# At the end of the program the last group's norms go ahead of the older group's, and VectorE sums the experts of the last two tiles

## The chip, the cores and the metric

The kernel runs on one core of a Trainium2 chip. The metric is the device time of one execution in microseconds. The engines are TensorE (PE in the rows; its weight loads are PEld), VectorE (DVE), ScalarE (ACT), GpSimd (POOL) and SyncE (SP, which issues the DMAs). Each runs its own queue of instructions in order, and they are tied together by semaphores alone.

## What is computed

The input is 4 sequences of 1024 tokens with 128 channels. One layer with its norms behind the blocks:

```
x = layernorm(x + attention(x))      # RMS norm, 16 heads of 64, segments of 64 tokens + 16 memory keys
x = layernorm(x + moe(x))

moe(x):  p = softmax(x @ gate_w + gate_b)            # 8 experts
         w = p * (p >= 0.1);  w = w / sum(w)
         sum over e of w[:, e] * (x @ expert_w[e] + expert_b[e])
```

All data are float32 at the interface. A layernorm needs per token a mean and a variance, then the reciprocal root of the variance, then (x - mean) * root.

## The kernel before

The tokens are cut into 8 groups of 512 (128 positions of each of the 4 sequences). A group has 4 tiles of 128 tokens, and 8 jobs of attention (2 halves of the heads by 4 tiles). The loops run over groups and jobs; the mixture of experts and both layernorms of a group run in the loop steps of the group after it. Behind the loops stands a tail, written out by hand, for what is left: the last two tiles of group 6 (`GROUPS - 2`, called the older group) and all of group 7 (`GROUPS - 1`, the last group). The order of each engine's queue in the tail is its order in the code. The diff touches the tail alone.

Layernorms work on halves of a group, b = 0 and 1, two tiles each. On VectorE `add_residual`, `statistics1` and `mean1` make the sum and its mean and variance (`bn_stats`, then `bn_aggr`); GpSimd's `rstd` adds eps and takes the power -0.5 (L412, L415); `layernorm1` on VectorE (L694) writes x1. TensorE transposes x1 (L980), ScalarE rounds it (L533), VectorE makes the rest of the split (`split_x1T`, L700), and TensorE multiplies by the gate (`gate`, L990 to L992) and by the experts (`experts`, L1001 to L1004). The logits get their bias on VectorE (L708), ScalarE takes the exponentials, and VectorE makes the weights in seven small steps (`gate_weights`, k = 0 to 6: `grec`, `gprob`, `gsel`, `wsum`, `wsafe`, `wrec`, `gw`).

The expert outputs come in halves of four experts, j = 0 to 7 for the four tiles (tile t has j = 2t and 2t + 1). `weigh` multiplies the first half by its weights in one instruction into z (L757) and adds the second half to it, an expert at a time (L764). z has two buffers, by t % 2, and four partial sums in each. GpSimd's `add_experts` adds these up (L441: four to two, L443: two to one) and adds x1 (L445), which gives r2 and increments `r2_done`. `statistics2`, `mean2`, `rstd2` and `layernorm2` (L774, L779, L412 and L415, L786) norm that, and SyncE stores half a group (L393).

Two waits matter for the order. x1 has one buffer per tile for all groups, so a new x1 waits until the old one was read by `add_experts`; and the last product of attention stands ahead of the transposes of x1 in TensorE's queue:

```
# layernorm1(group, b), VectorE
dve.wait_ge(rs1_done, 2 * group + b + 1)
wait(dve, r2_done, 4 * (group - 1) + 2 * b + 2)
# the tail of TensorE
attend(LAST - 1, JOBS - 1)
transpose_x1(GROUPS - 1, 0, LAST)
last_experts(GROUPS - 2, 7)
project_out(LAST - 1, JOBS - 1)
gate(GROUPS - 1, 0, LAST)
```

Of the kernel before, what the change touches and what calls it, by code (L numbers as in the profile page):

```python
# [8 lines left out]
ALU = mybir.AluOpType  # L9
# [8 lines left out]
GROUPS = SEQ // P  # L18
# [21 lines left out]
def post_norm_layer(nc, x, norm_w, wqk, wv, pmk, pmv, w_out, gate_w, expert_w, row_bias, expert_bias, cos, sin, mask,  # L40
                    ident, ident_bf, pick, out):
    ctx = ExitStack()
    with ctx:
        def sb(name, shape, dt=F32):
            return ctx.enter_context(nc.sbuf_tensor(name, shape, dt))

        def sem(name):
            return ctx.enter_context(nc.semaphore(name))
# [66 lines left out]
        x1 = sb("x1", [P, TILES, DIM])  # L115
# [13 lines left out]
        z = sb("z", [P, 2, PAIRS, DIM])  # L129
        r2_x2 = sb("r2_x2", [P, 2, TILES, DIM])  # L130
        r2, x2 = r2_x2[:, 0, :, :], r2_x2[:, 1, :, :]
        exp_raw = r2_x2[:, :, :, :].rearrange("p a t d -> p (a t d)")
        st2 = sb("st2", [P, TILES, 6])
# [86 lines left out]
        moe_ready = sem("moe_ready")  # L220
        z_done = sem("z_done")
        tree = sem("tree")
        r2_done = sem("r2_done")
        st2_done = sem("st2_done")
        mv2_done = sem("mv2_done")
# [14 lines left out]
        def wait(eng, s, count):  # L240

            if not isinstance(count, int) or count > 0:
                eng.wait_ge(s, count)
# [60 lines left out]
        def run(eng, step, first=2):  # L304

            for g in range(-1, first):
                for u in range(JOBS):
                    step(g, u)
            if first < GROUPS - 1:
                with eng.Fori(first, GROUPS - 1) as g:  # L310
                    for u in range(JOBS):
                        step(g, u)
            for u in range(JOBS):
                step(GROUPS - 1, u)
# [89 lines left out]
        def _(pool):  # L404
# [23 lines left out]
            def rstd1(group, b):  # L428

                rstd(b, mv1, ve1, rs1, mv1_done, ve1_done, rs1_done, 2 * group + b + 1)  # L430

            def rstd2(group, b):

                rstd(b, mv2, ve2, rs2, mv2_done, ve2_done, rs2_done, 2 * group + b + 1)

            def add_experts(group, t):

                tile = 4 * group + t
                part = z[:, t % 2, :, :]
                pool.wait_ge(z_done, 2 * (tile + 1))  # L440
                pool.tensor_tensor(part[:, 0:2, :], part[:, 0:2, :], part[:, 2:4, :], ALU.add).then_inc(tree, 1)  # L441
                pool.wait_ge(tree, 2 * tile + 1)
                pool.tensor_tensor(part[:, 0, :], part[:, 0, :], part[:, 1, :], ALU.add).then_inc(tree, 1)  # L443
                pool.wait_ge(tree, 2 * tile + 2)
                pool.tensor_tensor(r2[:, t, :], part[:, 0, :], x1[:, t, :], ALU.add).then_inc(r2_done, 1)  # L445
# [49 lines left out]
                    add_experts(half(g, u)[0], half(g, u)[1] // 2)  # L495

            run(pool, step)
            rstd2(GROUPS - 2, 0)
            add_experts(GROUPS - 2, 2)
            rstd1(GROUPS - 1, 0)  # L500
            add_experts(GROUPS - 2, 3)
            rstd1(GROUPS - 1, 1)
            rstd2(GROUPS - 2, 1)
            for b in range(2):
                for t in (2 * b, 2 * b + 1):
                    add_experts(GROUPS - 1, t)
                rstd2(GROUPS - 1, b)

        @block.scalar
# [106 lines left out]
        def _(dve):  # L616
# [67 lines left out]
            def mean1(group, b):  # L684
                for t in (2 * b, 2 * b + 1):
                    nc.vector.bn_aggr(mv1[:, t, :], st1[:, t, :]).then_inc(mv1_done, 1)

            def layernorm1(group, b):

                for t in (2 * b, 2 * b + 1):  # L690
                    if t % 2 == 0:
                        dve.wait_ge(rs1_done, 2 * group + b + 1)
                        wait(dve, r2_done, 4 * (group - 1) + 2 * b + 2)
                    nc.vector.tensor_scalar(x1[:, t, :], r1[:, t, :], mv1[:, t, 0:1], rs1[:, t:t + 1], ALU.subtract,  # L694
                                            ALU.mult).then_inc(x1_done, 1)

            def split_x1T(group, b):

                dve.wait_ge(x1_rounded, 2 * group + b + 1)
                nc.vector.tensor_tensor(x1T_lo[:, 2 * b:2 * b + 2, :].rearrange("p t q -> p (t q)"), ps_x1T,  # L700
                                        x1T_hi[:, 2 * b:2 * b + 2, :].rearrange("p t q -> p (t q)").bitcast(F32),
                                        ALU.subtract).then_inc(x1_split, 1)
# [12 lines left out]
            def gate_weights(group, b, k):  # L715

                count = 2 * group + b + 1
                if k == 0:
                    dve.wait_ge(gexp_done, 2 * count)
                    nc.vector.reciprocal(grec[:, :], gsum[:, :]).then_inc(grec_done, 1)  # L720
                if k == 1:
                    dve.wait_ge(grec_done, count)
                    nc.vector.tensor_tensor(gprob[:, :, :], gexp[:, :, :],
                                            grec[:, :].unsqueeze(2).to_broadcast([P, 2, EXPERTS]), ALU.mult
                                            ).then_inc(gprob_done, 1)
                if k == 2:
                    dve.wait_ge(gprob_done, count)
                    nc.vector.scalar_tensor_tensor(gsel[:, :, :], gprob[:, :, :], THRESHOLD, gprob[:, :, :],
                                                   ALU.is_ge, ALU.mult).then_inc(gsel_done, 1)
                if k == 3:  # L730
                    dve.wait_ge(gsel_done, count)
                    nc.vector.tensor_reduce(wsum[:, :], gsel[:, :, :], AX.X, ALU.add).then_inc(wsum_done, 1)
                if k == 4:
                    dve.wait_ge(wsum_done, count)
                    nc.vector.scalar_tensor_tensor(wsafe[:, :], wsum[:, :], 0.0, wsum[:, :], ALU.is_equal, ALU.add
                                                   ).then_inc(wsafe_done, 1)
                if k == 5:
                    dve.wait_ge(wsafe_done, count)
                    nc.vector.reciprocal(wrec[:, :], wsafe[:, :]).then_inc(wrec_done, 1)
                if k == 6:  # L740
                    dve.wait_ge(wrec_done, count)
                    nc.vector.tensor_tensor(gw[:, 2 * b:2 * b + 2, :], gsel[:, :, :],
                                            wrec[:, :].unsqueeze(2).to_broadcast([P, 2, EXPERTS]), ALU.mult
                                            ).then_inc(gw_done, 1)
# [25 lines left out]
            def statistics2(group, b):  # L770

                for t in (2 * b, 2 * b + 1):
                    dve.wait_ge(r2_done, 4 * group + t + 1)
                    last = nc.vector.bn_stats(st2[:, t, :], r2[:, t, :])  # L774
                last.then_inc(st2_done, 1)
# [5 lines left out]
            def layernorm2(group, b):  # L781

                dve.wait_ge(rs2_done, 2 * group + b + 1)
                wait(dve, stored[b], 16 * group)
                for t in (2 * b, 2 * b + 1):
                    nc.vector.tensor_scalar(x2[:, t, :], r2[:, t, :], mv2[:, t, 0:1], rs2[:, t:t + 1], ALU.subtract,  # L786
                                            ALU.mult).then_inc(x2_done, 1)
# [99 lines left out]
            def weigh_half(group, j):  # L887

                for e in range(PAIRS):
                    weigh(group, j, e)  # L890

            weigh_half(GROUPS - 2, 4)
            add_residual(GROUPS - 1, 0)
            statistics2(GROUPS - 2, 0)
# [3 lines left out]
            dve.wait_ge(st1_done, 2 * (GROUPS - 1) + 1)  # L898
            mean1(GROUPS - 1, 0)
            weigh_half(GROUPS - 2, 5)  # L900
            layernorm2(GROUPS - 2, 0)
            layernorm1(GROUPS - 1, 0)
            weigh_half(GROUPS - 2, 6)
            split_x1T(GROUPS - 1, 0)
            add_residual(GROUPS - 1, 1)
# [5 lines left out]
            for k in range(7):  # L911
                if 0 < k < PAIRS:
                    weigh(GROUPS - 2, 7, k)
                gate_weights(GROUPS - 1, 0, k)
            weigh_half(GROUPS - 1, 0)
            layernorm1(GROUPS - 1, 1)
            weigh(GROUPS - 1, 1, 0)
            statistics2(GROUPS - 2, 1)
            weigh(GROUPS - 1, 1, 1)
            split_x1T(GROUPS - 1, 1)  # L920
            weigh(GROUPS - 1, 1, 2)
            dve.wait_ge(st2_done, 2 * (GROUPS - 2) + 2)
            mean2(GROUPS - 2, 1)
# [8 lines left out]
            weigh_half(GROUPS - 1, 4)  # L932
            weigh_half(GROUPS - 1, 5)
            statistics2(GROUPS - 1, 0)
            weigh_half(GROUPS - 1, 6)
            dve.wait_ge(st2_done, 2 * (GROUPS - 1) + 1)
            mean2(GROUPS - 1, 0)
            weigh_half(GROUPS - 1, 7)
            layernorm2(GROUPS - 1, 0)
            statistics2(GROUPS - 1, 1)  # L940
            dve.wait_ge(st2_done, 2 * (GROUPS - 1) + 2)
            mean2(GROUPS - 1, 1)
            layernorm2(GROUPS - 1, 1)
# [307 lines left out]
```

## Time and profile before

| | |
|---|---|
| time, median of 3 runs | 532.02 us (531.08 to 532.46) |
| profiled execution, its time | 533.29 us |
| its span, first to last instruction | 531.5 us |
| TensorE busy (weight loads) | 473.0 us, 89% (387.2 us, 73%) |
| VectorE busy | 385.0 us, 72% |
| ScalarE busy | 371.6 us, 70% |
| GpSimd busy | 358.9 us, 68% |
| mean granted clock of TensorE | 0.973 |

The span is that of one profiled execution; the time includes what lies around it. Busy shares are over the whole span, while the change concerns the last 35 us of it, so these are read instruction by instruction. Times in the rows are microseconds from the start of the span. A row of the timeline gives start and duration, the engine, the line of the kernel, the operation, what it writes and reads with its shape, how many instructions are merged (x2), and in brackets how long the engine was idle before and whose end released it.

### The profile page before, as it was taken

How to read it: one execution, taken by the hardware profiler on the slowest of the kernel's cores; microseconds unless marked ns; L12 is line 12 of the kernel's file. 1: busy time of each engine (PE TensorE's matmuls, PEld its weight loads, DVE VectorE, ACT ScalarE, POOL GpSimd, SP SyncE). 2: the span in 40 equal slices, each digit the busy share in tenths (PEclk: the TensorE clock that was granted, in tenths of full speed). 3: DMA queues.
4: the chain of work that ended last, by engine and by line, in shares of the span. 5: the costliest groups of instructions: out<-in, count | busy, mean ns of one | idle time of the engine just before them, and what ended most of it. 6: DMA issues, size and time to landing. Idle time of an engine off the chain costs nothing.

```text
span 531.5 us, 17822 instructions
## 1 busy us (share of the span) xinstructions
PE 473.0 (89%) x6320; PEld 387.2 (73%) x6320; DVE 385.0 (72%) x950; ACT 371.6 (70%) x1635; POOL 358.9 (68%) x457
## 2 busy tenths in 40 slices
PE   1847888989999999999999999999999999889771
PEld 0534676768887888788887888888878888677651
DVE  4944597756786877778786878787777878754575
ACT  4357766888778877877788777877787777677210
POOL 2636646576768777867778786977787787744444
PEclk9988989999999999999999999999999999999976
DMA  7244532424334333333333333333333332310001
GB/s 211 72 102 126 129 99 65 109 73 108 80 79 104 106 80 89 94 91 96 96 99 78 105 84 87 99 106 86 83 102 82 104 94 71 84 52 12 12 1 30
DMA packets 104186, 46.22 MB, mean 87 GB/s; under 512 B 76496, under 2 KB 95440, under 8 KB 104112
## 3 DMA queue, kind: packets, MB, share of 16 engines
q1 hardware_dynamic: 104112, 45.19, 33.0%
q8 instruction: 51, 0.84, 0.7%
q14 instruction: 23, 0.19, 0.1%
HBM read 9.77 MB, written 2.10 MB: 22 GB/s over the span
## 4 chain that ended last, share of the span: by engine, by line
PE 48%; DVE 15%; POOL 10%; ACT 8%; issue 7%; DMA 5%; SPq 5%; POOLq 0%; DVEq 0%; ACTq 0%
PE ps_o L1040 7%; PE ps_p L1030 6%; DVE prod L808 5%; ACT prob L572 5%; SPq L385 5%; PE ps_t L1015 4%; PE ps_s L1074 4%; PE ps_qk L970 3%; PE ps_qk L972 3%; PE ps_qk L971 3%; POOL roped L481 3%; POOL roped L487 3%; DMA x_in<-in_x 2%; DMA qT<-roped 2%; DVE z L764 2%
## 5 line engine op out<-in xcount | busy, mean ns | idle before, releaser
L808 DVE TENSOR_TENSOR prod<-ps_qk,angle 128x512 f32<-128x512 f32 x248 | 156.5, 682 | 20.6 <-PE ps_qk L972 19.7
L572 ACT ACTIVATE prob<-ps_s,neg_max 128x80 f32<-128x80 f32 x512 | 160.1, 351 | 4.0 <-DVE neg_max L833 4.0
L481 POOL TENSOR_TENSOR roped<-prod 128x512 f32<-128x512 f32 x64 | 82.2, 1284 | 96.8 <-DVE prod L808 96.8
L587 ACT COPY values<-ps_v 64x256 f32<-64x256 f32 x256 | 94.0, 367 | 39.1 <-PE ps_v L958 36.0
L572 ACT ACTIVATION_READ_ACCUMULATOR prob<-ps_s,neg_max 128x1 f32 x512 | 118.5, 231 | 0.0
L423 POOL TENSOR_TENSOR prob_seg<-prob,rden 128x512 f32<-128x512 f32 x64 | 66.8, 1044 | 36.3 <-DVE rden L873 35.6
L487 POOL TENSOR_TENSOR roped<-prod 128x512 f32<-128x512 f32 x64 | 82.8, 1294 | 0.0
L520 ACT COPY probT_seg<-ps_t 128x512 f32<-128x512 f32 x64 | 37.5, 586 | 62.0 <-PE ps_v L1019 61.8
L1040 PE MATMUL ps_o<-probT_seg,values 64*64 64x64 f32 x2048 | 73.7, 222 | 0.1
L833 DVE TENSOR_REDUCE neg_max<-ps_s 128x8 f32<-128x640 f32 x64 | 52.4, 818 | 29.3 <-PE ps_s L1074 29.1
L1040 PEld LDWEIGHTS ps_o<-probT_seg,values 64*64 64x64 f32 x2048 | 65.0, 135 | 8.0 <-issue 0.6
L1030 PE MATMUL ps_p<-wout_sb,outT 128*128 128x128 f32 x512 | 68.5, 277 | 0.0
L970 PE MATMUL ps_qk<-xT_hi,wqk_hi 128*128 128x512 f32 x124 | 53.8, 434 | 11.4 <-DVE prod L808 4.6
L1030 PEld LDWEIGHTS ps_p<-wout_sb,outT 128*128 128x128 f32 x512 | 63.2, 194 | 0.0
L972 PE MATMUL ps_qk<-xT_hi,wqk_lo 128*128 128x512 f32 x124 | 49.9, 403 | 0.0
L1015 PE MATMUL ps_t<-ident_sb,prob_seg 128*128 128x128 f32 x256 | 42.1, 287 | 8.7 <-POOL prob_pm L425 8.7
L971 PE MATMUL ps_qk<-xT_lo,wqk_hi 128*128 128x512 f32 x124 | 49.7, 401 | 0.0
L1074 PE MATMUL ps_s<-kT,qT 64*64 64x80 f32 x2048 | 47.0, 231 | 0.0
L528 ACT COPY outT<-ps_o 128x512 f32<-128x512 f32 x64 | 40.1, 626 | 6.8 <-PE ps_o L1040 6.8
L1074 PEld LDWEIGHTS ps_s<-kT,qT 64*64 64x64 f32 x2048 | 43.3, 134 | 0.0
L970 PEld LDWEIGHTS ps_qk<-xT_hi,wqk_hi 128*128 128x128 f32 x124 | 23.8, 192 | 21.4 <-DVE z L764 6.5
L1015 PEld LDWEIGHTS ps_t<-ident_sb,prob_seg 128*128 128x128 f32 x256 | 26.9, 140 | 15.2 <-POOL prob_pm L425 10.0
(116 smaller groups left out, 904.2 us busy)
## 6 DMA issues: line engine op xcount, KB each, us to landing
kT<-roped SPq DMA_DIRECT2D x256, 64.0 KB, 2.1
qT<-roped SPq DMA_DIRECT2D x252, 64.0 KB, 2.0
x_in<-in_x SPq DMA_DIRECT2D x8, 256.0 KB, 2.9
x_res<-in_x SPq DMA_DIRECT2D x8, 256.0 KB, 3.1
out_dram<-r_x SPq DMA_DIRECT2D x16, 128.0 KB, 1.9
angle<-in_cos SPq DMA_DIRECT2D x16, 64.0 KB, 2.4
angle<-in_sin SPq DMA_DIRECT2D x16, 64.0 KB, 2.6
qT<-in_wqk SPq DMA_DIRECT2D x2, 256.0 KB, 5.5
```

The costliest lines, as they stand in the source:

```text
L423: pool.tensor_tensor(prob_seg[:, r, :, :], prob[:, r, :, 0:SEG], recip.to_broadcast([P, HALF, SEG]), ALU.mult)
L481: pool.tensor_tensor(roped[:, q, 0, :], prod[:, r, 0, :], prod[:, r, 1, :], ALU.subtract).then_inc(add_done[0], 1)
L487: pool.tensor_tensor(roped[:, q, 1, :], prod[:, r, 2, :], prod[:, r, 3, :], ALU.add).then_inc(add_done[1], 1)
L572: last = nc.scalar.activation(prob[:, r, i, :], score[:, i % 2, i // 2, :], ACT.Exp, bias=neg_max[:, r, i:i + 1], accum_out=den[:, r, i:i ...
L587: last = nc.scalar.copy(values[DH * hp:DH * hp + DH, (u + LEAD_QK) % JOBS, s, :, :].rearrange("p c d -> p (c d)"), ps_v[SEG * s:SEG * s + ...
L808: last = nc.vector.tensor_tensor(prod[:, r, k, :].rearrange("p (t q) -> p t q", q=P), bank[:, part, :].rearrange("p (t q) -> p t q", q=P), ...
L970: mm(bank[:, eo, :], wqk_hi[:, w, :], xT_hi[:, :], start=True, stop=False)
L972: mm(bank[:, eo, :], wqk_lo[:, w, :], xT_hi[:, :], start=False, stop=True).then_inc(qk_ready[eo], 1)
L1015: nc.tensor.transpose(ps_t[:, 0, P * c:P * c + P], prob_seg[:, r, 2 * c:2 * c + 2, :].rearrange("p a k -> p (a k)"), ident_sb[:, :])
L1030: last = mm(dst, outT[:, i % 2, c, :], wout_sb[:, CH * h + c, :], start=False, stop=h == 1 and c == CH - 1, skip_group_check=True)
L1040: last = mm(ps_o[rows, 0, P * c + SEG * s:P * c + SEG * s + SEG], values[rows, i, s, c, :], probT_seg[rows, i % 2, c, SEG * s:SEG * s + SE ...
L1074: last = mm(score[cols, hp, c, :], qT[h][rows, c, tok:tok + SEG], kT[h][rows, c, t * SEGS + s, :], start=False, stop=True, skip_group_chec ...
```

## The change

GpSimd's tail makes both first norms of the last group (`rstd1`) ahead of work for the older group, sums only two tiles of the last group, and makes the two last roots behind these. VectorE's tail has `layernorm1` of the last group's first half ahead of the older group's `layernorm2`, that of the second half inside the gate's steps (after k = 4), the split of x1's transposes ahead of the weighing it followed, and a new function `add_here`, which sums the experts of the tiles 2 and 3 of the last group with three VectorE additions. The statistics of the last half are then taken tile by tile, ahead of the first half's `layernorm2`.

```
@@ GpSimd, the tail @@
             run(pool, step)
+            rstd1(GROUPS - 1, 0)
             rstd2(GROUPS - 2, 0)
             add_experts(GROUPS - 2, 2)
-            rstd1(GROUPS - 1, 0)
+            rstd1(GROUPS - 1, 1)
             add_experts(GROUPS - 2, 3)
-            rstd1(GROUPS - 1, 1)
             rstd2(GROUPS - 2, 1)
+            for t in range(2):
+                add_experts(GROUPS - 1, t)
             for b in range(2):
-                for t in (2 * b, 2 * b + 1):
-                    add_experts(GROUPS - 1, t)
                 rstd2(GROUPS - 1, b)
@@ VectorE, a new function @@
+            def add_here(t):
+
+                part = z[:, t % 2, :, :]
+                dve.wait_ge(z_done, 8 * (GROUPS - 1) + 2 * (t + 1))
+                nc.vector.tensor_tensor(part[:, 0:2, :], part[:, 0:2, :], part[:, 2:4, :], ALU.add
+                                        ).then_inc(last_tree, 1)
+                dve.wait_ge(last_tree, 3 * (t - 2) + 1)
+                nc.vector.tensor_tensor(part[:, 0, :], part[:, 0, :], part[:, 1, :], ALU.add).then_inc(last_tree, 1)
+                dve.wait_ge(last_tree, 3 * (t - 2) + 2)
+                nc.vector.tensor_tensor(r2[:, t, :], part[:, 0, :], x1[:, t, :], ALU.add).then_inc(last_tree, 1)
+                dve.wait_ge(last_tree, 3 * (t - 2) + 3)
+
@@ VectorE, the tail @@
             weigh_half(GROUPS - 2, 5)
+            layernorm1(GROUPS - 1, 0)
             layernorm2(GROUPS - 2, 0)
-            layernorm1(GROUPS - 1, 0)
             weigh_half(GROUPS - 2, 6)
...
                 if 0 < k < PAIRS:
                     weigh(GROUPS - 2, 7, k)
                 gate_weights(GROUPS - 1, 0, k)
+                if k == 4:
+                    layernorm1(GROUPS - 1, 1)
             weigh_half(GROUPS - 1, 0)
-            layernorm1(GROUPS - 1, 1)
+            split_x1T(GROUPS - 1, 1)
             weigh(GROUPS - 1, 1, 0)
             statistics2(GROUPS - 2, 1)
             weigh(GROUPS - 1, 1, 1)
-            split_x1T(GROUPS - 1, 1)
             weigh(GROUPS - 1, 1, 2)
...
             statistics2(GROUPS - 1, 0)
+            add_here(2)
             weigh_half(GROUPS - 1, 6)
             dve.wait_ge(st2_done, 2 * (GROUPS - 1) + 1)
             mean2(GROUPS - 1, 0)
             weigh_half(GROUPS - 1, 7)
+            nc.vector.bn_stats(st2[:, 2, :], r2[:, 2, :])
+            add_here(3)
+            nc.vector.bn_stats(st2[:, 3, :], r2[:, 3, :]).then_inc(st2_done, 1)
             layernorm2(GROUPS - 1, 0)
-            statistics2(GROUPS - 1, 1)
             dve.wait_ge(st2_done, 2 * (GROUPS - 1) + 2)
             mean2(GROUPS - 1, 1)
             layernorm2(GROUPS - 1, 1)
```

## Rows read from the trace of the kernel before

**Rows 1.** The chain of work that ended last: start, duration, what

```profile
509.82 0.45 POOL r_x L445
...
510.51 0.71 POOL rs L415
```

**Rows 2.** Timeline of VectorE in the tail

```profile
502.45 0.60 DVE L694 TENSOR_SCALAR x<-r,mv,rs 128x128 f32<-128x128 f32 x2 [1.95 <-POOL rs L415]
...
505.68 0.42 DVE L675 TENSOR_TENSOR r<-ps_p,x_res 128x256 f32<-128x256 f32 x1 [1.27 <-PE ps_p L1030]
...
507.11 0.24 DVE L686 BATCH_NORM_AGGREGATE mv<-st 128x2 f32<-128x6 f32 x2
...
507.97 0.17 DVE L728 SCALAR_TENSOR_TENSOR gsel<-gprob 128x16 f32<-128x16 f32 x1
508.05 0.35 DVE L764 SCALAR_TENSOR_TENSOR z<-ps_s,gw,z 128x128 f32<-128x128 f32 x1
...
508.51 0.72 DVE L735 SCALAR_TENSOR_TENSOR wsafe<-wsum 128x2 f32<-128x2 f32 x1
509.26 0.17 DVE L739 RECIPROCAL wrec<-wsafe 128x2 f32<-128x2 f32 x1
...
511.25 0.60 DVE L694 TENSOR_SCALAR x<-r,mv,rs 128x128 f32<-128x128 f32 x2 [0.75 <-POOL rs L415]
...
512.79 0.42 DVE L700 TENSOR_TENSOR x1T_lo<-ps_t,x1T_hi 128x256 fp32r<-128x256 f32 x1
...
514.81 0.18 DVE L708 TENSOR_TENSOR logit<-ps_t,row_bias_sb 128x16 f32<-128x16 f32 x1 [0.95 <-PE ps_t L992]
...
516.51 0.17 DVE L723 TENSOR_TENSOR gprob<-gexp,grec 128x16 f32<-128x16 f32 x1
...
516.85 0.17 DVE L728 SCALAR_TENSOR_TENSOR gsel<-gprob 128x16 f32<-128x16 f32 x1
...
521.06 0.48 DVE L774 BATCH_NORM_STATS2 st<-r_x 128x6 f32<-128x128 f32 x2
...
523.38 1.27 DVE L786 TENSOR_SCALAR r_x<-r_x,mv,rs 128x128 f32<-128x128 f32 x2
...
528.55 0.60 DVE L786 TENSOR_SCALAR r_x<-r_x,mv,rs 128x128 f32<-128x128 f32 x2 [1.09 <-POOL rs L415]
```

**Rows 3.** Timeline of TensorE: weight loads of the last attention product, transposes of x1

```profile
500.60 1.01 PEld L1040 LDWEIGHTS ps_o<-probT_seg,values 64*64 64x64 f32 x32
...
503.10 0.44 PE L980 MATMUL ps_t<-ident_sb,x 128*128 128x128 f32 x2 [1.35 <-DVE x L694]
...
511.90 0.44 PE L980 MATMUL ps_t<-ident_sb,x 128*128 128x128 f32 x2 [2.95 <-DVE x L694]
```

**Rows 4.** One stretch: length, busy PE, PEld, DVE, ACT, POOL, granted clock, DMA

```profile
512.00:516.00 4.00, 4.00 (x16) 3.24 (x16) 2.88 (x13) 1.05 (x5) 2.06 (x5) 0.58 0.01 4
```

**Rows 5.** Timeline of GpSimd in the tail

```profile
498.73 0.71 POOL L415 TENSOR_TENSOR rs<-ve,half_neg 128x2 f32<-128x2 f32 x1
...
508.48 0.73 POOL L441 TENSOR_TENSOR z<-z 128x256 f32<-128x256 f32 x1 [6.07 <-DVE z L764]
...
514.64 0.73 POOL L441 TENSOR_TENSOR z<-z 128x256 f32<-128x256 f32 x1
515.45 0.46 POOL L443 TENSOR_TENSOR z<-z 128x128 f32<-128x128 f32 x1
515.99 0.46 POOL L445 TENSOR_TENSOR r_x<-z,x 128x128 f32<-128x128 f32 x1
...
527.53 0.19 POOL L412 TENSOR_TENSOR ve<-mv,ln_eps 128x2 f32<-128x2 f32 x1 [0.69 <-DVE mv L779]
```

**Rows 6.** All instructions of one line: duration min/median/max in ns

```profile
L728 DVE SCALAR_TENSOR_TENSOR gsel<-gprob x16: 165/178/1218, 124.8 to 516.9; 128x16 f32<-128x16 f32 x16
```

**Rows 7.** VectorE's instructions by line and shape: busy us, mean ns of one

```profile
L757 DVE TENSOR_TENSOR z<-ps_qk,gw 128x512 f32<-128x512 f32 x29 | 20.0, 689 | 5.2 <-PE ps_qk L1004 5.1
...
L634 DVE TENSOR_TENSOR wqk_lo<-qT,wqk_hi 128x512 fp32r<-128x512 f32 x4 | 2.8, 692 | 0.1
```

More of the change, by code:

```diff
@@ L222, in post_norm_layer @@
         tree = sem("tree")
+        last_tree = sem("last_tree")
         r2_done = sem("r2_done")
```

## The prediction

> **What bounds the kernel now.** The page comes first, then the chain of waits over the last 50 us, because the diff touches only instructions behind the loops: everything before about 498 us runs as it did. The chain shows the pattern of this stretch [rows 1]: GpSimd's third expert add and then its power (the last step of a reciprocal root) stand directly on the path, at 509.82 and 510.51, between two pieces of VectorE's. So the end is a ping-pong between VectorE and GpSimd. The timeline of each engine gives the places. VectorE waits 1.95 us until 502.45 and 0.75 us until 511.25, both times for GpSimd's root, before it can write x1 of the last group [rows 2]; TensorE, which needs that x1 for its transposes, stands idle 1.35 us before 503.10 and 2.95 us before 511.90 [rows 3]. After the second gap TensorE's granted clock is 0.58 in the stretch 512 to 516, that is mostly the 1.2 GHz level [rows 4], and VectorE waits 0.95 us for the gate's logits until 514.81 [rows 2]. From there VectorE is nearly without a gap, until it has only GpSimd's adds and norm to wait for: layernorm2 of the last half starts at 528.55 [rows 2].
>
> **Step A, the first norm goes ahead.** Now GpSimd makes the older group's root (its power runs 498.73 to 499.44), sums a tile, and only then makes the last group's root [rows 5]. After the change the last group's root is first. Its statistics are ready at most a pair of aggregations later than the older group's (0.24 us, [rows 2]), so it ends near 499.6, and x1, 0.60 us of VectorE [rows 2], is there at 500.2. If GpSimd's next root (0.20 and 0.71 us) gets in between, x1 is there at 501.1. Both are early enough, since TensorE's weight loads for the last attention product run 500.60 to 501.61 [rows 3] and the transposes are queued behind them. They can start at 501.62 and not at 503.10: **-1.48 us**. What stands behind them in TensorE's queue moves along: the last expert half of the older group, the last output projection, which releases the residual add at 505.68, and the gate. ScalarE's copy of the attention output is ahead of its rounding of x1 and doesn't hold this up. The older group's layernorm2, its root and its tile sum come later by about a microsecond, hidden in the time in which VectorE waited: 1.95 us, and 1.27 us ahead of 505.68 [rows 2]. Its store is issued later too; SyncE's queue then holds only the stores. Without that cover the price would be layernorm2's 0.60 us.
>
> **Step B, the second norm goes ahead.** Shifted by 1.48, the aggregation at 507.11 [rows 2] ends at 505.87, and the root runs from 505.95 (a hop of 0.08, as from 508.05 + 0.35 to 508.48 [rows 2, 5]) for 0.98 us (527.53 [rows 5] to 528.55 [rows 2], less a hop of 0.04 back) to 506.93. In this stretch VectorE meets GpSimd. The row to look at is `wsafe`: 2 elements per lane, 0.72 us, from 508.51 to 509.23 [rows 2], while GpSimd's add runs 508.48 to 509.21 [rows 5]. The tiny instruction waits until GpSimd's is over. Over all groups the similar `gsel` has a median of 178 ns and a maximum of 1218 [rows 6]. In the new order `gsel` falls at 507.97 - 1.48 = 506.49, inside the power, and ends at 506.95 in place of 506.66: +0.29 (bounds: 0 if it slips past, 0.7 for a whole power). The Trainium skill (SBUF — State Buffer, SBUF: two separate sides) states that VectorE and GpSimd share one pair of ports as an exclusive lock, held for the whole instruction, by a VectorE instruction with two SBUF inputs among others; it speaks against this change, which puts six such adds on VectorE. The 0.72 us agrees with it; by the rule as by the row the sum is the one below, and without any lock it would be 0.69 us better.
>
> The older group's last tile sum then starts at 508.48 - 1.48 + 0.29 = 507.29 and lasts 1.79 us (508.48 to 510.27 [rows 1, 5]), to 509.08. The norm is there before it, yet x1 can't be written: `layernorm1` also waits for `r2_done` of that last sum, which still reads the old x1. So the move doesn't free x1 at 506.95; it takes only the root (0.95 us, 510.27 to 511.22 [rows 1]) off the path. x1 starts at 509.11 and not at 511.25: **-2.14 us** (A's 1.48, less 0.29, plus 0.95).
>
> **Step C, the order on VectorE.** Before, the end of the gate's weights and a weighing filled the wait for x1; now they are queued behind it (k = 4), as is everything else. From x1's start to the second logits VectorE has: x1 0.60; the two small gate instructions 0.20 each with their waits (`wrec` 0.17 and 0.03); a weighing of 0.69 [rows 7]; split 0.42; four scaled adds of 0.35; two statistics 0.48; two aggregations 0.24 [rows 2]. That is 4.23, less about 0.08 at eight places where the next instruction enters early (508.05 against 507.97 + 0.17): 3.59 us, so the logits at 512.70. TensorE needs about the same: transposes 0.65 after x1's start (511.25 to 511.90 [rows 2, 3]) at 509.76, the split 0.89 later at the earliest, at 510.7 by VectorE's queue, and the logits 2.02 after the split (512.79 to 514.81, at the low clock). That gives 512.74, at the full clock less, so the clock decides nothing here. Logits at 512.74 and not 514.81: **-2.07 us**. Here the gain passes from waiting to a VectorE that is busy throughout.
>
> **Step D, a new meeting.** Where VectorE no longer waits, GpSimd is relatively later: the older group's second pair of aggregations ends near 512.5, one scaled add ahead of the logits, its root (0.08 and 0.98) near 513.56, and the tile sum behind it covers 513.5 to 515.3, its second and third add starting 0.81 and 1.35 us in [rows 5]. `gprob` and `gsel` (516.51 and 516.85 [rows 2]) fall at 514.44 and about 515.0, inside those two adds, and were outside before: about 0.2 us each, **+0.40 us** (bounds 0 and 0.92, both whole adds).
>
> **Step E, VectorE sums the last two tiles.** No row has this add. The nearest are a TENSOR_TENSOR of 512 columns with both inputs in SBUF, 692 ns [rows 7], and the residual add of 256 columns, 0.42 us [rows 2]; the line through them gives 0.29 at 128 columns. With a wait of 0.03 after each, as from the end of `wsafe` at 509.23 to `wrec` at 509.26 [rows 2], a tile costs 0.42 + 0.29 + 0.29 + 0.09 = 1.10 us. Bounds: 1.0 without the waits, 1.79 if VectorE needed what GpSimd does; I take 1.10, since the SBUF row is the same instruction. Before, from the statistics at 521.06 to the last layernorm2 at 528.55 it takes 7.49 us. After: the same stretch to 523.38, 2.32 us; a tile 1.10; statistics 0.20; a tile 1.10; statistics 0.20; layernorm2 of the first half 0.60, free of GpSimd's adds, with which it took 1.27 [rows 2]; aggregation 0.24; hop 0.08, root 0.98, hop 0.04. That is 6.86: **-0.63 us**. GpSimd's only work there, the root of the first half, ends under the last weighing. The last store is as before.
>
> **Sum.** -2.07 + 0.40 - 0.63 = -2.30 us. The profiled execution took 533.29 us with a span of 531.5; it becomes 530.99 and 529.2. Its time is 1.27 above the median of the runs, 532.02, so the forecast for the median is 529.7 us, 0.43% faster. A measurement can tell about 0.3%, 1.6 us, from no change.
>
> **Rivals.** *No holding*: the small VectorE instructions slip past GpSimd's. The loop's median of 178 ns for `gsel` speaks for it, `wsafe` against. Gain 2.30 + 0.29 + 0.40 = 2.99, 529.0 us. *First half hidden*: TensorE isn't free at 501.62, or x1 is later, and the transposes stay at 503.10. For it: x1 now runs beside GpSimd's next root. Against: the weight loads' end. Then A's 1.48 is gone and 0.82 remains, 531.2 us, within 0.3%. *Held everywhere*: B and D at their upper bounds (0.41 and 0.52 more) and the root of 0.91 against the VectorE adds; 0.46 remains, 531.6 us, within 0.3%. *Slower*: the six VectorE adds are the bound. If each were held as `gsel` once was (1.218 us), step E would cost 7.3 + 0.2 against 2.2, +5.3, and the kernel would be 3.0 us slower, 535.0. It is slower by over 0.3% once the six cost more than 2.2 + 2.3 + 1.6 = 6.1 us together, 1.0 each. Against it: GpSimd has 0.9 us of work there. That the norm simply waits for the old sum, so that the move does less than it says, is already in B.
>
> **How the numbers follow.** Forecast 0.55, no holding 0.15, first half hidden 0.13, held everywhere 0.12, slower 0.05. The first two are faster by over 0.3%: 0.70; the next two are within it: 0.25; slower 0.05. The predicted time is the forecast's. The range goes from 528.5, half a microsecond under no holding for what the runs differ among themselves (531.08 to 532.46), to 531.4, between the two cases of no change; left out are the slower case and the far half of held everywhere.
>
> **What would show it.** TensorE's transposes of x1 right behind the last attention product, near 501.6; x1 of the second half near 509.1, released by GpSimd's third add and not by its root; no VectorE wait ahead of the second logits near 512.7; `gsel` over 0.4 us twice; six VectorE adds of 0.42 and 0.29; and 6.9 us from the last group's first statistics to the last layernorm2. I am wrong if x1 is released by something else, if VectorE waits for TensorE after 512.7, or if the VectorE adds are held.

## The result and the profile after

Eight runs of the changed kernel have a median of 528.80 us (525.87 to 530.60), eight of the kernel before beside them 531.84 (530.78 to 532.77): ratio 0.9937 with an interval of 0.9918 to 0.9956, that is 3.4 us (the medians alone differ by 3.0), where the forecast had 2.3, or a ratio of 0.9956. That is the edge of the interval, so the time alone hardly tells the two apart; the traces do. The profiled execution took 525.87 us with a span of 523.9. Its 7.6 us less span don't all belong to the change: the last group's first residual add starts at 493.06 and not at 497.02, so 3.96 us of the difference lie ahead of the first changed instruction. Other traces of the changed kernel have that add at 497.03, 494.99 and 495.80, a second one of the kernel before at 495.62. So what counts from here on is the **tail**, from the start of that add to the end of the span: 34.48 us before, 30.84 in this trace. Before, it starts here:

```profile
497.02 0.42 DVE L675 TENSOR_TENSOR r<-ps_p,x_res 128x256 f32<-128x256 f32 x1 [1.32 <-PE ps_p L1030]
```

The timeline of VectorE after the change; its line numbers from 223 on are one to seventeen higher than before (L695 is the L694 of before, L787 its L786), and L897, L900 and L902 are the new adds. The numbers shift a little more in some of the experiments.

```profile
493.06 0.42 DVE L676 TENSOR_TENSOR r<-ps_p,x_res 128x256 f32<-128x256 f32 x1 [1.32 <-PE ps_p L1047]
...
495.64 0.60 DVE L695 TENSOR_SCALAR x<-r,mv,rs 128x128 f32<-128x128 f32 x2
...
500.28 0.42 DVE L676 TENSOR_TENSOR r<-ps_p,x_res 128x256 f32<-128x256 f32 x1 [1.13 <-PE ps_p L1047]
...
502.58 0.17 DVE L729 SCALAR_TENSOR_TENSOR gsel<-gprob 128x16 f32<-128x16 f32 x1
...
503.12 0.72 DVE L736 SCALAR_TENSOR_TENSOR wsafe<-wsum 128x2 f32<-128x2 f32 x1
504.99 0.60 DVE L695 TENSOR_SCALAR x<-r,mv,rs 128x128 f32<-128x128 f32 x2 [1.15 <-POOL r_x L446]
...
508.42 0.16 DVE L709 TENSOR_TENSOR logit<-ps_t,row_bias_sb 128x16 f32<-128x16 f32 x1
...
510.11 0.16 DVE L724 TENSOR_TENSOR gprob<-gexp,grec 128x16 f32<-128x16 f32 x1
...
510.45 0.18 DVE L729 SCALAR_TENSOR_TENSOR gsel<-gprob 128x16 f32<-128x16 f32 x1
...
511.00 0.16 DVE L736 SCALAR_TENSOR_TENSOR wsafe<-wsum 128x2 f32<-128x2 f32 x1
...
511.40 0.47 DVE L743 TENSOR_TENSOR gw<-gsel,wrec 128x16 f32<-128x16 f32 x1
511.78 0.74 DVE L787 TENSOR_SCALAR r_x<-r_x,mv,rs 128x128 f32<-128x128 f32 x2
...
514.26 0.48 DVE L775 BATCH_NORM_STATS2 st<-r_x 128x6 f32<-128x128 f32 x2
514.66 0.41 DVE L897 TENSOR_TENSOR z<-z 128x256 f32<-128x256 f32 x1
515.10 0.29 DVE L900 TENSOR_TENSOR z<-z 128x128 f32<-128x128 f32 x1
515.43 0.29 DVE L902 TENSOR_TENSOR r_x<-z,x 128x128 f32<-128x128 f32 x1
...
519.10 0.59 DVE L787 TENSOR_SCALAR r_x<-r_x,mv,rs 128x128 f32<-128x128 f32 x2
...
520.92 0.60 DVE L787 TENSOR_SCALAR r_x<-r_x,mv,rs 128x128 f32<-128x128 f32 x2 [1.08 <-POOL rs L416]
```

Against [rows 2], counted from the start of the tail: x1 of the second half starts at 11.93 (before 14.23) and is released by GpSimd's third add (L446), not by its root; the second logits come at 15.36 (17.79) without a wait for TensorE; from them to the older group's second `layernorm2` it is 3.36 us (3.77); from the first statistics to the last `layernorm2` 6.66 (7.49). In the stretch of 3.77 us before, `wsafe` of the second gate was held for 0.72 us by a GpSimd add that ran from 517.37 to 518.10:

```profile
517.39 0.72 DVE L735 SCALAR_TENSOR_TENSOR wsafe<-wsum 128x2 f32<-128x2 f32 x1
...
518.58 0.73 DVE L786 TENSOR_SCALAR r_x<-r_x,mv,rs 128x128 f32<-128x128 f32 x2
```

TensorE, as in [rows 3]: the first transposes have no idle time ahead of them, the second still 2.09 us.

```profile
497.71 0.44 PE L997 MATMUL ps_t<-ident_sb,x 128*128 128x128 f32 x2
...
505.65 0.44 PE L997 MATMUL ps_t<-ident_sb,x 128*128 128x128 f32 x2 [2.09 <-DVE x L695]
```

GpSimd, as in [rows 5]: the power of the second root (502.31), and GpSimd's adds that meet the two gates.

```profile
502.31 0.71 POOL L416 TENSOR_TENSOR rs<-ve,half_neg 128x2 f32<-128x2 f32 x1
503.09 0.73 POOL L442 TENSOR_TENSOR z<-z 128x256 f32<-128x256 f32 x1
...
509.30 0.73 POOL L442 TENSOR_TENSOR z<-z 128x256 f32<-128x256 f32 x1
510.11 0.49 POOL L444 TENSOR_TENSOR z<-z 128x128 f32<-128x128 f32 x1
510.68 0.46 POOL L446 TENSOR_TENSOR r_x<-z,x 128x128 f32<-128x128 f32 x1
511.09 0.74 POOL L442 TENSOR_TENSOR z<-z 128x256 f32<-128x256 f32 x1
```

Two things differ from the forecast here. `gsel` at 502.58 lies inside the power and takes 0.17 us. And in the second gate `gprob` gets in at 510.11 in the same instant as GpSimd's add, which then takes 0.49 and not 0.46; `wsafe` slips in ahead of the second sum, and only `gw` is held, until that add ends at 511.83.

### The profile page after: what moved, and what is told of

It reads as the page before. It is cut to its first block, busy times and chain, and to the rows that moved or that the text cites. A ratio compares the mean times of both kernels' runs of the same rounds, so it can differ in the third digit from the quotient of the medians.

```text
span 523.9 us, 17823 instructions
## 1 busy us (share of the span) xinstructions
PE 469.9 (90%) x6320; PEld 384.5 (73%) x6320; DVE 385.1 (74%) x956; ACT 371.4 (71%) x1635; POOL 356.0 (68%) x451
## 4 chain that ended last, share of the span: by engine, by line
PE 51%; DVE 15%; ACT 9%; POOL 8%; issue 7%; SPq 5%; DMA 4%; POOLq 0%; DVEq 0%; ACTq 0%
PE ps_o L1057 8%; PE ps_p L1047 6%; DVE prod L809 5%; ACT prob L573 5%; PE ps_t L1032 4%; SPq L386 4%; PE ps_qk L987 4%; PE ps_s L1091 4%; PE ps_qk L989 3%; PE ps_qk L988 3%; POOL roped L482 2%; DVE z L765 2%; DMA x_in<-in_x 2%; POOL roped L488 2%; PE ps_qk L1018 2%
```

## The experiments

All tails below are read as above, from each run's trace. x1 and logits are the starts of the second x1 and of the second logits, counted from the start of the tail. The last two columns are the stage in which the kernels differ most: the granted clock of TensorE from the second x1 to the second logits (1.00 is 2.4 GHz throughout, 0.50 is 1.2 GHz), and the stretch from these logits to the older group's second `layernorm2`.

| run | tail | x1 | logits | clock | stretch |
|---|---|---|---|---|---|
| before, twice | 34.48, 34.48 | 14.23, 14.24 | 17.79, 17.73 | 0.69, 0.71 | 3.77, 3.77 |
| changed, four traces | 30.84, 30.77, 31.91, 31.70 | 11.93 in all | 15.36, 15.36, 16.07, 15.45 | 0.90, 1.00, 0.59, 0.70 | 3.36, 3.36, 3.79, 4.17 |
| e1_first_half | 33.69 | 12.80 | 16.97 | 0.55 | 3.76 |
| e2_norms_only | 32.57 | 11.93 | 15.42 | 0.74 | 4.21 |
| e3_sums_only | 33.42 | 14.21 | 17.43 | 0.87 | 3.90 |
| e4_own_x1, twice | 29.90, 29.88 | 10.69, 10.70 | 14.43, 14.43 | 1.00, 1.00 | 3.35, 3.36 |
| e5_sums_after_gate | 32.14 | 11.93 | 15.36 | 0.88 | 3.06 |
| e6_adds_met | 32.55 | 11.93 | 15.43 | 0.77 | 4.19 |
| e7_powers_met | 31.85 | 11.94 | 16.02 | 0.60 | 3.78 |
| e8_x1_ahead | 29.65 | 10.00 | 14.23 | 1.00 | 3.35 |
| e9_busy_gap, three traces | 30.85, 30.88, 30.84 | 11.96, 11.96, 11.94 | 15.39, 15.39, 15.37 | 1.00 in all | 3.37, 3.37, 3.36 |

**The parts.** e1_first_half is the kernel before with two moves:

```
-            rstd2(GROUPS - 2, 0)                       # GpSimd
-            add_experts(GROUPS - 2, 2)
             rstd1(GROUPS - 1, 0)
+            rstd2(GROUPS - 2, 0)
+            add_experts(GROUPS - 2, 2)
...
-            layernorm2(GROUPS - 2, 0)                  # VectorE
             layernorm1(GROUPS - 1, 0)
+            layernorm2(GROUPS - 2, 0)
```

> Only the last group's first norm goes ahead, on GpSimd and on VectorE. The measure is the tail, from the start of the last group's first residual add to the end of the span: 34.48 us before, 30.84 us in the changed kernel. If TensorE is free as soon as the last attention product's weights are loaded, its transposes start some 1.4 us earlier and all behind them moves along: tail 33.0 to 33.2, time about 0.27% less. If the first half was hidden (the rival), the transposes move but the wait for the second x1 takes it back: tail 34.2 to 34.5, no change.

Measured: ratio 0.9986 (0.9965 to 1.0006), which by itself shows no change, tail 33.69. The second x1 starts 1.43 us earlier, as expected, but the logits only 0.8: VectorE waits 1.31 us for TensorE ahead of them (0.95 before), whose granted clock is 0.55 in this stretch (0.69 before). The transposes take 0.69 us and not 0.44 [rows 3]. The window from x1 to the logits (length, busy PE, PEld, DVE, ACT, POOL, granted clock, DMA):

```profile
506.91:511.08 4.17, 3.51 (x14) 3.07 (x14) 2.58 (x12) 0.37 (x1) 1.38 (x3) 0.55 0.02 4
```

Neither expectation fits: the move isn't hidden, but part of it is given back by the clock.

e2_norms_only is the changed kernel with `add_here` out and GpSimd's four sums as before:

> The changed kernel without VectorE's sums: GpSimd sums all four last tiles as before. If the norms give what the changed kernel's trace shows up to the last group's first statistics (2.83 us), the tail is 31.6 to 31.7 and the time 0.5% less. If the forecast's sizes hold instead (GpSimd holding gprob and gsel), it is 32.8. If the sums on VectorE are needed for the norms' gain (GpSimd's queue otherwise too long), it is over 33.

Ratio 0.9960 (0.9942 to 0.9979), tail 32.57, close to the forecast's sizes and not to those of the changed kernel's first trace. The logits come as there, 0.06 us later, yet the stretch behind them is 0.85 us longer. In VectorE's timeline every two-input step of the gate is held now:

```profile
513.65 0.41 DVE L724 TENSOR_TENSOR gprob<-gexp,grec 128x16 f32<-128x16 f32 x1
514.24 0.36 DVE L729 SCALAR_TENSOR_TENSOR gsel<-gprob 128x16 f32<-128x16 f32 x1
...
514.97 0.71 DVE L736 SCALAR_TENSOR_TENSOR wsafe<-wsum 128x2 f32<-128x2 f32 x1
```

The same instructions, in the same order on each engine, take 3.36 or 4.2 us, by which engine is 0.1 us earlier: GpSimd's sum starts 0.88 us behind the logits in the first trace of the changed kernel and 0.81 here.

e3_sums_only is the changed kernel with the norms in the old order:

> The kernel before with VectorE's sums alone, the norms in the old order. By the changed kernel's trace the end from the first statistics to the last layernorm2 shrinks by 0.83 us: tail 33.6 to 33.7, time 0.15% less. By the forecast's step E it is 0.63 us, 33.85. By the slower rival (adds held by GpSimd) the six adds take over 0.5 us each and the tail grows.

Tail 33.42, with 6.65 us from the first statistics to the last `layernorm2`, so the sums give 0.84. The tail is a little shorter than expected, since the logits come 0.3 us earlier than before, at a clock of 0.87. The ratio, 1.0006 (0.9988 to 1.0024), doesn't show the 0.2% of this tail. Executions differ by some 4 us ahead of the tail; why these twelve came out so is not settled. In the other timed kernels the ratio agrees with the tail to 0.2% or better.

**What decides the stretch.** Two more traces of the changed kernel, unaltered:

> The changed kernel once more, for a second trace. Between the second logits and the older group's second layernorm2 the kernel before takes 3.77 us, the changed kernel 3.36, the norms alone 4.21, though the instructions there are the same; the orders of gprob and of GpSimd's second add differ by 0.07 us. If the meeting is decided afresh in each execution, this trace shows 3.4 or 4.2 and the tail 30.8 or 31.7; if the changed kernel always has the short one, 3.36 and 30.8.

> The changed kernel a third time, for the same question: 3.4 us (tail 30.8) or 4.2 us (tail 31.7) between the second logits and the older group's second layernorm2. The part ahead of the tail, 493.06 us in the first trace against 497.02 in the kernel before, should differ by as much between these traces of one kernel, if that difference has nothing to do with the change.

They gave 30.77 and 31.91 with a new value for the stretch, 3.79. In the third trace VectorE waits for the logits again, and `wsafe` is held:

```profile
511.06 0.17 DVE L709 TENSOR_TENSOR logit<-ps_t,row_bias_sb 128x16 f32<-128x16 f32 x1 [0.40 <-PE ps_t L1009]
...
513.66 0.72 DVE L736 SCALAR_TENSOR_TENSOR wsafe<-wsum 128x2 f32<-128x2 f32 x1
```

The windows from x1 to the logits, first the second trace and then the third (length, busy PE, PEld, DVE, ACT, POOL, granted clock, DMA):

```profile
508.96:512.39 3.43, 2.77 (x16) 2.11 (x16) 3.36 (x14) 0.37 (x1) 0.07 (x1) 1.00 0.02 5
```

```profile
506.92:511.06 4.14, 3.48 (x14) 3.04 (x14) 3.52 (x15) 0.37 (x1) 0.48 (x2) 0.59 0.01 4
```

With the clock at 2.4 GHz until the gate is done, the logits come at 15.36; at 1.2 GHz from the start of the transposes, at 16.07; where it falls in between, at 15.42 to 15.45. GpSimd's sum of the last group's first tile isn't tied to the logits: it starts 4.31 us behind x1 at the full clock, 4.54 in the third trace. So the clock sets how far behind the logits it starts: 0.88 us (stretch 3.36), 0.40 (3.79), 0.79 to 0.81 (4.2). A second trace of the kernel before shows whether that side of the comparison holds still:

> The kernel before once more, for a second trace of its tail. If the tail is set by the code, it is 34.4 to 34.6 us again and the second logits come 17.79 us after its start; if TensorE's clock shifts the logits as in the changed kernel's third trace, they come 17.2 to 18.5 us after it and the tail is as much shorter or longer. The stretch from the logits to the older group's second layernorm2 should be 3.7 to 4.0 us.

It does in these two traces: tail 34.48, logits 17.73 after the first residual add, stretch 3.77. Two traces don't show that it always does: e1 and e3, with the same idle time of 2.95 to 2.96 us ahead of these transposes, have a clock of 0.55 and 0.87, and there the way from x1 to the logits takes 4.17 and 3.22 us (3.56 and 3.49 before).

To test whether the clock is the cause, e9_busy_gap gives TensorE something to do in the gap of 2.09 us:

```
             for j in range(3):
                 last_experts(GROUPS - 1, j)
+            for k in range(6):      # results unused
+                mm(ps_v[:, 0, :], x1T_hi[:, 0, :], exp_hi[:, 0:512], start=True, stop=True)
             transpose_x1(GROUPS - 1, 1, LAST)
```

> The changed kernel with six additional products of 128x512 on TensorE, results unused, in its idle time ahead of the second transposes of x1 (2.09 us idle; the products take 1.4). If the low clock behind that gap delays the second logits in some executions (16.07 us after the start of the tail in the third trace, 15.36 in the other two), the granted clock stays 1.00 here until the gate's products are done and the logits come at 15.3 to 15.4 without a wait for TensorE. If the clock doesn't depend on the gap, the granted clock behind it is as before, near 0.6.

Then, with the unaltered kernel on the same chip:

> The changed kernel, timed beside the next two. Its tail should again be one of 30.8, 31.6 to 31.8 or 31.9 us, by the granted clock between the second x1 and the second logits (0.84 and more; about 0.7; about 0.6), and its median near 0.9937 of the kernel before.

> Six spare products in TensorE's gap, timed. If the low clock behind the gap is what makes the changed kernel's tail differ from execution to execution, the granted clock is 1.00 there, the tail 30.8 once more, and the median lies 0.1 to 0.15% (the mean over the three outcomes, 0.6 us, less what is lucky already) under that of the changed kernel. If the first trace of it was chance, its tail is at 31.6 or 31.9 in this one or the next.

> The same once more, for a third trace: tail 30.8 and granted clock 1.00 if the spare products hold the clock; 31.6 to 31.9 and 0.6 to 0.7 in at least one of the three if not.

All three traces have 1.00 and a tail of 30.84 to 30.88, the unaltered kernel had 0.70 and 31.70 this time. The idle time that is left ahead of the transposes, in the first of the three, and the clock row of the third:

```profile
508.17 0.44 PE L997 MATMUL ps_t<-ident_sb,x 128*128 128x128 f32 x2 [0.70 <-DVE x L695]
```

```profile
506.40:509.83 3.43, 2.77 (x16) 2.12 (x16) 3.36 (x14) 0.37 (x1) 0.07 (x1) 1.00 0.02 5
```

Over all kernels with the new order, eight traces have the idle time of 2.09 to 2.11 us ahead of the transposes, and their clocks go from 0.59 to 1.00; six have 0.98 or less (e4, e8, e9), all with 1.00. Each clock comes with its stretch: 0.59 and 0.60 with 3.8, 0.70 to 0.77 with 4.2, 0.90 and above with 3.4 (e5 apart, whose sums start later). So the clock is what makes the tail differ. It isn't seen in the time: e9_timed has 0.9935 (0.9915 to 0.9954), the changed kernel beside it 0.9934 (0.9909 to 0.9960). The expected 0.1% is less than these intervals can tell.

e5_sums_after_gate keeps GpSimd's adds away from the gate:

```
+            pool.wait_ge(gw_done, 2 * (GROUPS - 1) + 2)
             for t in range(2):
                 add_experts(GROUPS - 1, t)
...
-            statistics2(GROUPS - 1, 0)
             add_here(2)
+            statistics2(GROUPS - 1, 0)
```

> The changed kernel with one more wait: GpSimd starts the sums of the last group's first two tiles after the gate's weights are done, so that none of its adds meets gprob, gsel, wsafe or gw; the first statistics stand behind VectorE's first tile sum. If GpSimd's adds hold these instructions, the stretch from the second logits to the older group's second layernorm2 falls to 3.0 to 3.1 us in every execution (3.77 before, less 0.56 for wsafe and 0.14 for gw) and the tail to 30.4 to 30.6. If they were slow by themselves, it stays at 3.4 or more. The sums come later by about 2 us; if that binds (the second weighing of tile 3 waits for the second sum), the tail grows by up to 1 us.

The stretch is 3.06 us, as expected of steps that nothing holds, but the late sums cost more than that: VectorE waits 1.08 us for z, which the first sum still reads (GpSimd's L446 ends at 517.99; the row names no releaser, the code waits for `r2_done` of that sum). Not the second weighing of tile 3 but the first of tile 2 binds. Tail 32.14, ratio 0.9957 (0.9938 to 0.9975).

```profile
515.89 0.17 DVE L744 TENSOR_TENSOR gw<-gsel,wrec 128x16 f32<-128x16 f32 x1
...
518.08 0.69 DVE L759 TENSOR_TENSOR z<-ps_qk,gw 128x512 f32<-128x512 f32 x1 [1.08 <-issue]
```

**Which work of GpSimd holds VectorE.** Behind the root of the last group's first half, two additional instructions on spare data, in one kernel adds, in the other powers:

```
                 rstd2(GROUPS - 1, b)
+                if b == 0:
+                    for k in range(2):
+                        pool.tensor_tensor(spare[:, k, :, :], x_in[:, 0:2, :], x_in[:, 2:4, :], ALU.add)       # e6_adds_met
+                        pool.tensor_tensor(spare[:, 2 * k:2 * k + 2], ve2[:, 0:2], half_neg[:, 0:2], ALU.pow)  # e7_powers_met
```

> The changed kernel with two additional GpSimd adds of 128x256 on spare data behind the root of the last group's first half, so that they run beside VectorE's sum of the last tile. This is the slower rival at its place. If GpSimd's adds hold every VectorE add with two inputs in SBUF, the sum of the last tile takes up to 1.4 us (two adds of 0.73) and more instead of 1.10, and the tail grows by 0.3 to 0.7 us; if they share the memory, nothing changes (tail 30.8).

> The changed kernel with two additional GpSimd powers of 128x2 in the place where the kernel before this one had two adds of 128x256, beside VectorE's sum of the last tile. If a GpSimd power holds VectorE as its adds do, which step B of the forecast assumed, the tile's sum takes 1.7 to 1.9 us; if it doesn't, as gsel inside the power in five traces suggests, it takes 1.10 us.

The sum of the last tile on VectorE, with the adds (GpSimd 520.12 to 521.70) and with the powers (520.90 to 522.35):

```profile
520.28 0.84 DVE L901 TENSOR_TENSOR z<-z 128x256 f32<-128x256 f32 x1
521.15 0.69 DVE L904 TENSOR_TENSOR z<-z 128x128 f32<-128x128 f32 x1
521.88 0.29 DVE L906 TENSOR_TENSOR r_x<-z,x 128x128 f32<-128x128 f32 x1
```

```profile
521.07 0.41 DVE L901 TENSOR_TENSOR z<-z 128x256 f32<-128x256 f32 x1
521.51 0.29 DVE L904 TENSOR_TENSOR z<-z 128x128 f32<-128x128 f32 x1
521.84 0.29 DVE L906 TENSOR_TENSOR r_x<-z,x 128x128 f32<-128x128 f32 x1
```

```profile
520.90 1.45 POOL L512 TENSOR_TENSOR spare<-ve,half_neg 128x2 f32<-128x2 f32 x2
```

1.93 us against 1.09: two adds of GpSimd cost VectorE 0.84 us, two powers nothing. The tails agree, if each is put beside the trace of the changed kernel with the same stretch: e6's 32.55 is 0.85 longer than 31.70 (0.3 to 0.7 was expected), e7's 31.85 no longer than 31.91. e6's ratio is 0.9962 (0.9940 to 0.9984); e7 has one execution. The adds and the powers differ in size as well as in operation, and no run separates the two. That this power holds nothing stood already in the trace of the kernel before, in the gate of an earlier group, where `wsafe` lies inside a power that ran from 470.38 to 471.09:

```profile
470.55 0.16 DVE L735 SCALAR_TENSOR_TENSOR wsafe<-wsum 128x2 f32<-128x2 f32 x1
```

**Past the changed kernel.** e4_own_x1 gives the last group's second x1 a buffer `x1_last` of its own, read by the transposes and `add_here`, so that `layernorm1` needs no `r2_done`:

```
-                        wait(dve, r2_done, 4 * (group - 1) + 2 * b + 2)
+                        if not (isinstance(group, int) and group == GROUPS - 1 and b):
+                            wait(dve, r2_done, 4 * (group - 1) + 2 * b + 2)
```

> The changed kernel with a buffer of its own for the last group's x1 of the second half, so that layernorm1 doesn't wait for the older group's last tile sum. If that wait is what binds (1.15 us of VectorE's idle time ahead of x1 in the changed kernel), x1 starts about 1.1 us earlier and the tail falls to 29.6 to 30.0, less what GpSimd's adds of that sum now hold of the layernorm (up to 0.4). If something behind it binds (the gate's logits on TensorE, VectorE's own work), the tail stays at 30.8.

> The x1 buffer of its own, timed beside the others. TensorE's gap is 0.98 us in it and not 2.09. If a shorter gap keeps the clock as the spare products do, its tail is 29.9 again and its median the lowest of the four, 0.8% under the kernel before; if the first trace was a lucky one, the tail is 30.6 to 31.

Ratios 0.9919 (0.9892 to 0.9945) and 0.9896 (0.9869 to 0.9923), tails 29.90 and 29.88, clock 1.00 both times: x1 starts 1.24 us earlier, so the wait for the old sum was what bound it. Of that, 0.31 us go to steps now queued beside GpSimd's adds.

e8_x1_ahead has e4's buffer, moves that `layernorm1` ahead of the older group's last scaled add and leaves `wsafe` out of the tail, so that `wrec` reads `wsum`. From its edit, the first gate's steps:

```
-                if 0 < k < PAIRS:
+                if 0 < k < 3:
                     weigh(GROUPS - 2, 7, k)
-                gate_weights(GROUPS - 1, 0, k)
                 if k == 4:
                     layernorm1(GROUPS - 1, 1)
+                    weigh(GROUPS - 2, 7, 3)
+                else:
+                    gate_weights(GROUPS - 1, 0, k)
```

> The kernel with the x1 buffer of its own, the second layernorm1 ahead of the older group's last weighing, so that it meets none of GpSimd's adds, and without wsafe in the tail: the largest of eight probabilities is at least 0.125, so the sum of the kept ones is never 0 and the reciprocal can take it directly. x1 should start some 0.7 us earlier than with the buffer alone, and the gate's second steps save 0.2 us or, where wsafe was held, 0.7. Tail 28.8 to 29.3 against 29.90, time 1.0% under the kernel before. If TensorE's gate binds now, the tail stays near 29.9.

x1 is 0.7 us earlier, the tail only 0.25 shorter (29.65), ratio 0.9914 (0.9890 to 0.9939): the expectation failed. TensorE's gate doesn't bind: it waits 0.81 us for VectorE's split. From x1 to the logits it takes 4.23 us, in e4 3.74. GpSimd's sum now starts behind x1, and `gw` meets it in the place of `wsafe`:

```profile
504.55 0.60 DVE L702 TENSOR_SCALAR x_last<-r,mv,rs 128x128 f32<-128x128 f32 x2
...
505.51 0.74 DVE L751 TENSOR_TENSOR gw<-gsel,wrec 128x16 f32<-128x16 f32 x1
```

## Why the prediction was right or wrong

The mechanism held in the main and its size was short: the changed kernel's four tails have a mean of 31.31, a gain of 3.17 where the sum had 2.30. The steps that failed are D, in its one price of +0.40, which measured -0.41 to +0.40, and C, in its sentence that the clock decides nothing.

- **A** (-1.48): 1.43 in the trace and in e1 alone. The rival *first half hidden* is out.
- **B** (-2.14): -2.30. The place was right: GpSimd's third add releases x1, and e4 shows what that wait is worth. Wrong was the 0.29 for `gsel` inside the power; this power holds nothing (e7), and a row of the kernel before said so (`wsafe` at 470.55). Without it the step's terms give 2.43; of the 0.13 that are missing, 0.05 are A's, and 0.08 lie between the end of the third add and x1 (0.11 us, where the step took 0.03).
- **C** (-2.07): -2.20 in the mean of four, but 1.7 to 2.4. At the full clock VectorE needs 3.43 us from x1 to the logits (3.59 expected), and then TensorE at the low clock comes later than it. The text took the two for equal within 0.04 us and went on as if that were a margin. Its way for TensorE wasn't the slowest either: before, the clock was 0.94 from x1 to the split and 0.50 behind it (1.54 and 2.02 us), in the third trace 0.71 and 0.50 (1.76 and 2.38). There VectorE waits 0.40 us for TensorE, which the prediction named as a sign of being wrong.
- **D** (+0.40): -0.41, -0.41, +0.02 and +0.40. It isn't one cost but three, and the forecast's is what happens in one of four traces, in e2 and in e6. It priced the meeting at one alignment that was known to about 0.1 us, while the result turns on less. The mean is -0.10, so D carries 0.50 of the 0.87 missing; it was bounded from 0 to 0.92, and its gain was excluded although `wsafe` of this gate, held for 0.72 us before (517.39 above), was there to be freed.
- **E** (-0.63): -0.84. The adds are as priced (1.09 and 1.10); the 0.2 are early entries of neighbours that the sum left out.
- *No holding* has the number that comes nearest (2.99, or 529.0 us), but by chance: steps are held, `wsafe` for 0.72 us in the first gate, `gprob` for 0.38 to 0.41 in the traces with 4.2, and without any holding the stretch is 3.06 (e5).
- *Held everywhere* and *slower*: the holding is real where GpSimd adds run (e6, 0.84 us for two), and there were none at the VectorE sums.

The Trainium skill (SBUF — State Buffer, SBUF: two separate sides) states that the shared pair of ports is held for its whole instruction by whichever starts first, a VectorE instruction with two inputs in SBUF or one of GpSimd that reads SBUF. GpSimd's adds agree: 0.72 for `wsafe` until the add ends. The other way round there is little to see: 0.49 for a GpSimd add of 0.46 that starts with `gprob`. The power, which reads its two inputs from SBUF as well, doesn't agree: 0.71 us, and `gsel` inside it takes 0.17. Here the measurement decides: these roots of 128x2 are no danger to VectorE's two-input steps.

## What to carry to other kernels

When a change takes the waits out of a stage, look which instructions of two engines become neighbours, and try each alignment within the uncertainty of the sum; where the outcomes differ, carry them all with a chance, not the one that the arithmetic hits. Before a meeting is priced, look in the trace at hand for the same two instructions side by side: the power beside `wsafe` was there. A buffer that is still read can bind more than the order of queues: e4's 1 KB per lane gained another 0.9 us of tail with no instruction added. An engine's clock counts where its work is within a few tenths of a microsecond of the path, even if it isn't on it.

## What the runs showed of the hardware

- A GpSimd power of 128x2 (0.71 us) doesn't hold a VectorE add with both inputs in SBUF (0.41 and 0.29 beside it); a GpSimd add of 128x256 does (0.84 and 0.69). Whether the operation or the size makes the difference is open.
- With idle time of 2.09 us ahead of the second transposes, TensorE's clock between x1 and the logits was granted at 0.90, 1.00, 0.59 and 0.70 in four executions of one program; with 0.70 us of idle time behind spare products (e9), 0.98 in e4 and 0.15 in e8, at 1.00 in six of six.
- One program's span ahead of its tail differs by up to 4 us between executions (493.06 to 497.03), which is more than the whole change.
